# Four-stage Flamingo layer pair on 8 cores: contexts and value weights loaded ahead of the streams, new engine orders

**Profile.** The page is one execution under the profiler, slowest core; times in us unless marked ns, Lnnn a source line. Parts: engine busy times, 40 slices in busy tenths (PEclk is TensorE's granted clock), DMA queues, the critical chain, the costliest instruction groups (busy, mean ns, idle before and its releaser), DMA issues.

```text
span 126.7 us, 3590 instructions; the slowest of 8 cores (125.5 to 126.7 us)
## 1 busy us (share of the span) xinstructions
PE 116.5 (92%) x1264; PEld 97.2 (77%) x1264; DVE 99.4 (78%) x321; ACT 56.1 (44%) x152; POOL 38.7 (31%) x77
## 2 busy tenths in 40 slices
PE   6977999999999989999999998899996999979891
PEld 6866998998888768776878877687785988667660
DVE  0345999579989996989895999798897979994671
ACT  4011092375520136110717646364575688539800
POOL 0226789500192016000718601706080001000240
PEclk9999988888999999999999999999999999999999
DMA  3999999999810000000000000000000000000022
GB/s 82 202 278 294 302 321 319 359 349 357 287 59 5 0 3 5 0 0 0 5 5 0 0 5 0 5 3 0 0 5 0 0 5 10 0 0 5 0 83 83
DMA packets 3185, 10.89 MB, mean 86 GB/s; under 512 B 352, under 2 KB 1120, under 8 KB 2912
## 3 DMA queue, kind: packets, MB, share of 16 engines
q1 hardware_dynamic: 3168, 10.67, 27.1%
HBM read 10.14 MB, written 0.52 MB: 84 GB/s over the span
## 4 chain that ended last, share of the span: by engine, by line
PE 65%; DVE 14%; issue 8%; DMA 7%; SPq 2%; DVEq 1%; POOL 1%; ACT 0%
PE bank L950 40%; PE bank L983 7%; DMA held<-data 7%; PE bank L993 6%; PE bank L1010 6%; DVE held L760 3%; PE bank L955 3%; PE bank L1000 2%; SPq L319 2%; PE bank L1123 1%; DVE held L606 1%; DVE b_wt L738 1%; DVE e_ty L788 1%; DVEq L301 1%; DVE e_smx L767 1%
## 5 line engine op out<-in xcount | busy, mean ns | idle before, releaser
L452 ACT ACTIVATE held<-bank 128x512 f32<-128x512 f32 x32 | 16.7, 607 | 11.0 <-PE bank L1000 10.8
L760 DVE SCALAR_TENSOR_TENSOR held<-bank,b_wt,held 128x256 f32<-128x256 f32 x32 | 15.3, 480 | 1.5 <-PE bank L950 0.2
L950 PE MATMUL bank<-held 128*128 128x128 f32 (+1 forms) x80 | 13.5, 315 | 1.5 <-DMA held<-data 1.5
L950 PEld LDWEIGHTS bank<-held 128*128 128x128 f32 x80 | 11.5, 204 | 2.2 <-DMA held<-data 1.8
L950 PE MATMUL bank<-we_h,b_th 128*128 128x512 f32 x32 | 11.6, 445 | 0.0
L950 PE MATMUL bank<-we_h,b_tl 128*128 128x512 f32 x32 | 10.2, 398 | 0.0
L767 DVE TENSOR_REDUCE c_smx<-bank 128x4 f32<-128x512 f32 x16 | 10.1, 680 | 0.1
L950 PE MATMUL bank<-we_l,b_th 128*128 128x512 f32 x32 | 10.1, 397 | 0.0
L767 DVE TENSOR_REDUCE e_smx<-bank 128x4 f32<-128x512 f32 x16 | 10.0, 679 | 0.1
L942 DVE SCALAR_TENSOR_TENSOR d_wx<-held,d_e 128x512 f32 x12 | 8.7, 741 | 1.8 <-issue 0.9
L950 PE MATMUL bank<-d_t,d_wx 128*128 128x128 f32 x64 | 8.9, 284 | 0.0
(11 more groups left out here) (168 smaller groups left out, 273.6 us busy)
## 6 DMA issues: line engine op xcount, KB each, us to landing
held<-data SPq DMA_DIRECT2D x1, 3072.0 KB, 26.2
held<-data SPq DMA_DIRECT2D x4, 512.0 KB, 11.7
held<-data SPq DMA_DIRECT2D x5, 256.0 KB, 9.1
held<-data SPq DMA_DIRECT2D x3, 384.0 KB, 8.7
held<-data SPq DMA_DIRECT2D x1, 1024.0 KB, 16.0
held<-data SPq DMA_DIRECT2D x1, 640.0 KB, 27.1
out<-e_out SPq DMA_DIRECT2D x4, 128.0 KB, 1.7
held<-data SPq DMA_DIRECT2D x1, 320.0 KB, 6.0
```

Source lines behind the costliest of these rows:

```text
L452: nc.scalar.activation(pt[s][g][:, :, :], tiles(psum(f"{s}_u{g}", t)), ACT.Exp).then_inc(sem[f"{s}_u.free"], 1)
L760: nc.vector.scalar_tensor_tensor(stream[t], psum(s[:4], t)[:, i * D:(i + 1) * D], b_wt[now][:, e:e + 1], stream[t], ALU.mult, ALU.add).the ...
L950: return nc.tensor.matmul(dst, lhs, rhs, start=k == 0, stop=k == last)
```

**Starting point.**

- time, median of 3 runs: 128.86 us (128.62 to 128.88)
- profiled execution, its own time: 128.5 us
- span of its slowest core: 126.7 us (cores 125.5 to 126.7)
- granted clock, die 0 / die 1: 0.977 / 0.993
- PE busy: 116.5 us (92%), 1264 products
- VectorE busy: 99.4 us (78%)
- ScalarE / GpSimd busy: 56.1 us (44%) / 38.7 us (31%)

**Computes.**

```python
x = x + tanh(g_xattn[0]) * L0_xattn(layernorm(x), ctx, ctx)   # stage a: retention, decay mask
x = x + tanh(g_ffn[0])   * L0_ffn(layernorm(x))               # stage b: 8 experts, top 2
x = x + tanh(g_xattn[1]) * L1_xattn(ctx, layernorm(x), ctx)   # stage c: 16 heads
x = x + tanh(g_ffn[1])   * L1_ffn(layernorm(x))               # stages d, e: mixed projections, 16 heads
# x: (32, 128, 256) f32, ctx: (32, 128, 256) f32

def L0_xattn(query, key, value, Wq, Wk, Wv):
    q, k, v = query @ Wq.T, key @ Wk.T, value @ Wv.T
    q, k = xpos(q, inverse_scale=False), xpos(k, inverse_scale=True)
    return ((q @ k.T) * decay_mask) @ v
```

**Modification.** The loads are grouped anew and issued in another order. One load `ctx` brings the contexts of batches 1 to 3 together; it and the value weights stand ahead of every x. Columns are float32 of 128 partitions, so 256 columns are 128 KB.

| load, before | KB | sum | load, after | KB | sum |
|---|---|---|---|---|---|
| x0 | 193 | 193 | ctx0 (ctxt0, wk0) | 384 | 384 |
| ctx0 (ctxt0, wk0) | 384 | 577 | v (wv0) | 256 | 640 |
| x1 (x1, ctxt1, decay) | 320 | 897 | ctx (ctxt1 to 3) | 384 | 1024 |
| turn | 173 | 1070 | x0 | 193 | 1217 |
| x2 (x2, ctxt2) | 256 | 1326 | x1 (x1, x2) | 256 | 1473 |
| q (wq0, turn_q) | 384 | 1710 | turn | 173 | 1646 |
| x3 (x3, ctxt3) | 256 | 1966 | x3 | 128 | 1774 |
| v (wv0) | 256 | 2222 | q (wq0, turn_q, decay) | 448 | 2222 |

PE begins with two `idle` steps in place of six, and takes `a_k.0 a_v.0 a_k.1 a_v.1 a_k.2` ahead of the first transposes. One `idle` step stands in the middle of its list and one at its end. All four compute engines get new orders, some steps go from VectorE to GpSimd or back, and every bank is given anew.

```diff
 "pe":
-  idle.0 idle.1 idle.2 idle.3 idle.4 idle.5 a_k.0 a_tr.0 a_k.1 a_k.2 a_tr.1 a_q.0 a_q.1 a_k.3 a_r.0 a_v.0 a_v.1 a_r.1 a_tr.2
-  a_tr.3 a_o.0 a_o.1 a_q.2 a_v.2 a_v.3 a_q.3 c_k.0 b_tr.0 b_tr.1 c_k.1 b_g.0 b_g.1 c_k.2 a_r.2 a_r.3 b_m1.0 a_o.2 a_o.3 b_w.0
+  idle.0 idle.1 a_k.0 a_v.0 a_k.1 a_v.1 a_k.2 a_tr.0 a_v.2 a_tr.1 a_q.0 a_q.1 a_k.3 a_r.0 a_tr.2 a_v.3 a_r.1 a_tr.3 a_o.0
+  a_o.1 a_q.2 a_q.3 c_k.0 c_k.1 c_k.2 a_r.2 b_tr.0 b_tr.1 a_r.3 b_g.0 b_g.1 a_o.2 a_o.3 b_m2.0 b_m0.0 b_w.0 b_w.1 b_m1.0
...
+  c_ub.3 d_tr.1 c_o.2 d_h.1 d_v.0 c_v.3 idle.2 d_lg.1 d_k.0 d_q.0 d_tr.2 c_o.3 d_h.2 d_q.1 e_s.0 d_k.1 d_lg.2 d_tr.3 d_v.1
...
+  e_ua.2 e_ub.2 d_v.3 e_ua.3 e_mt.3 e_v.2 e_ub.3 e_o.0 e_o.1 e_v.3 e_o.2 e_b.3 e_o.3 idle.3
 "dve":
-  warm.0 a_st.0 a_ag.0 a_nm.0 a_st.1 a_ag.1 a_k.0 a_st.2 a_nm.1 a_ag.2 a_k.1 a_st.3 a_q.0 a_ag.3 a_qa.0 a_q.1 a_nm.2 a_qa.1
-  a_k.2 a_ka.2 a_r.0 a_r.1 a_k.3 a_o.0 a_o.1 b_st.0 b_st.1 a_q.2 b_ag.0 b_ag.1 we_lo1.0 b_nm.0 a_qa.2 b_nm.1 a_q.3 b_lo.0
+  warm.0 a_st.0 a_ag.0 a_st.1 a_ag.1 a_nm.0 a_k.0 a_nm.1 a_st.2 a_ka.0 a_ag.2 a_k.1 a_st.3 a_ag.3 a_q.0 a_qa.0 a_nm.2 a_q.1
+  a_r.0 a_qa.1 a_k.2 a_r.1 a_o.0 a_o.1 b_st.0 b_st.1 b_ag.0 b_ag.1 a_q.2 a_qa.2 a_k.3 a_ka.3 a_q.3 we_lo1.0 a_qa.3 we_lo2.0
...
 "sp":
-  in_x0.0 in_ctx0.0 in_x1.0 in_turn.0 in_x2.0 in_q.0 in_x3.0 in_v.0 in_we0.0 in_we1.0 in_q1.0 in_we2.0 in_k1.0 in_vp.0
-  in_we3.0 in_rows.0 in_mix.0 in_c1.0 e_out.0 e_out.1 e_out.2 e_out.3
+  in_ctx0.0 in_v.0 in_ctx.0 in_x0.0 in_x1.0 in_turn.0 in_x3.0 in_q.0 in_we0.0 in_we2.0 in_rows.0 in_k1.0 in_we1.0 in_we3.0
+  in_mix.0 in_vp.0 e_out.0 e_out.1 e_out.2 e_out.3
...
 BANK = {
-    "idle": "7 7 7 7 7 7", "a_k": "0 2 3 7", "a_tr": "1 4 5 6", "a_q": "5 6 1 5", "a_r": "1 4 5 0", "a_v": "0 2 4 2",
+    "idle": "7 7 2 3", "a_k": "0 2 4 2", "a_v": "1 3 6 3", "a_tr": "5 7 1 5", "a_q": "0 5 4 0", "a_r": "7 0 1 2", "a_o": "7 1 4 1",
...
```

More of the change, by code:

```diff
@@ L40 @@
     "ctx0": [("ctxt0", KT * P), ("wk0", KT * D)],
+    "ctx": [("ctxt1", KT * P), ("ctxt2", KT * P), ("ctxt3", KT * P)],
     "x0": [("x0", D), ("ident", P), ("eps", 2)],
@@ L44 @@
         E0), ("wgate", KT * E0), ("scales", 3), ("pick", GH)],
-    "q": [("wq0", KT * D), ("turn_q", 2 * P)],
-    "x1": [("x1", D), ("ctxt1", KT * P), ("decay", P)],
+    "q": [("wq0", KT * D), ("turn_q", 2 * P), ("decay", P)],
+    "x1": [("x1", D), ("x2", D)],
+    "x3": [("x3", D)],
     "k1": [("wk1", KT * D)],
-    "x2": [("x2", D), ("ctxt2", KT * P)],
     "we0": [("we0", KT * 2 * D)],
     "we1": [("we1", KT * 2 * D)],
-    "x3": [("x3", D), ("ctxt3", KT * P)],
     "we2": [("we2", KT * 2 * D)],
@@ L54 @@
     "rows": [("be", D), ("bc1", D), ("bo", D)],
[L55 to L58, removed]
+    "vp": [("wq1", KT * D), ("vp0", H * BLK), ("vp1", H * BLK), ("vp2", H * BLK), ("vp3", H * BLK)],
+    "mix": [("wc1", KT * D), ("wh", KT * P), ("wo", KT * D), ("wx", E1 * 3 * KT * D)],
 }
@@ L66 @@
     "pe": """
-        idle.0 idle.1 idle.2 idle.3 idle.4 idle.5 a_k.0 a_tr.0 a_k.1 a_k.2 a_tr.1 a_q.0 a_q.1 a_k.3 a_r.0 a_v.0 a_v.1 a_r.1 a_tr.2
-        a_tr.3 a_o.0 a_o.1 a_q.2 a_v.2 a_v.3 a_q.3 c_k.0 b_tr.0 b_tr.1 c_k.1 b_g.0 b_g.1 c_k.2 a_r.2 a_r.3 b_m1.0 a_o.2 a_o.3 b_w.0
-        b_w.1 b_m0.0 b_be.0 b_be.1 b_m2.0 b_m3.0 b_tr.2 b_tr.3 b_m0.1 b_g.2 b_g.3 b_m2.1 b_m1.1 b_m1.2 b_m3.1 c_tr.0 b_w.2 b_m0.2
-        c_q.0 b_w.3 b_be.2 b_m2.2 c_s.0 c_tr.1 b_be.3 b_m1.3 c_q.1 b_m3.2 c_s.1 c_mt.0 b_m0.3 c_ua.0 c_ub.0 b_m2.3 c_mt.1 b_m3.3
@@ new lines @@
+        a_o.1 a_q.2 a_q.3 c_k.0 c_k.1 c_k.2 a_r.2 b_tr.0 b_tr.1 a_r.3 b_g.0 b_g.1 a_o.2 a_o.3 b_m2.0 b_m0.0 b_w.0 b_w.1 b_m1.0
+        b_tr.2 b_be.0 b_tr.3 b_m3.0 b_g.2 b_g.3 b_m0.1 b_be.1 b_m1.1 b_m2.1 b_m3.1 b_m0.2 b_w.2 b_m1.2 b_be.2 c_tr.0 b_m2.2 c_q.0
+        b_m3.2 c_tr.1 c_s.0 c_q.1 b_w.3 b_m0.3 c_s.1 c_mt.0 b_m1.3 c_ua.0 b_be.3 c_ub.0 b_m2.3 b_m3.3 c_v.0 c_mt.1 c_tr.2 c_ua.1
+        c_ub.1 c_q.2 c_o.0 c_tr.3 c_s.2 c_k.3 c_q.3 c_v.1 d_tr.0 c_mt.2 c_s.3 c_ua.2 c_ub.2 d_h.0 c_o.1 d_lg.0 c_v.2 c_mt.3 c_ua.3
@@ L75 @@
+        c_ub.3 d_tr.1 c_o.2 d_h.1 d_v.0 c_v.3 idle.2 d_lg.1 d_k.0 d_q.0 d_tr.2 c_o.3 d_h.2 d_q.1 e_s.0 d_k.1 d_lg.2 d_tr.3 d_v.1
+        e_s.1 e_mt.0 d_h.3 e_ua.0 e_ub.0 d_k.2 d_lg.3 d_q.2 e_ua.1 e_mt.1 e_v.0 e_ub.1 d_k.3 e_s.2 d_q.3 e_v.1 d_v.2 e_mt.2 e_s.3
+        e_ua.2 e_ub.2 d_v.3 e_ua.3 e_mt.3 e_v.2 e_ub.3 e_o.0 e_o.1 e_v.3 e_o.2 e_b.3 e_o.3 idle.3
     """,
     "act": """
-        a_tr.0 a_tr.1 a_v.0 we_hi0.0 a_v.1 a_tr.2 gates.0 we_hi1.0 a_tr.3 a_v.2 a_v.3 b_tr.0 b_tr.1 b_hi.0 we_hi2.0 c_k.0 b_e.0
@@ L78 @@
[L78 to L81, removed]
@@ L82 @@
-        e_p0.2 e_p1.2 e_p2.2 e_mt.3 e_p3.2 e_yb.0 e_yb.1 d_v.3 e_p0.3 e_p1.3 e_p2.3 e_p3.3 e_yb.2
+        a_tr.0 a_tr.1 gates.0 a_v.0 a_v.1 we_hi0.0 a_tr.2 a_tr.3 a_v.2 we_hi1.0 a_v.3 we_hi2.0 b_tr.0 b_tr.1 b_hi.0 b_hi.1 b_e.0
+        b_e.1 we_hi3.0 c_k.0 b_w.0 b_w.1 c_k.1 b_tr.2 b_tr.3 b_hi.2 c_k.2 b_e.2 b_e.3 b_w.2 c_tr.0 b_hi.3 c_q.0 c_tr.1 b_w.3 c_q.1
+        c_mt.0 c_p0.0 c_p1.0 c_p2.0 c_p3.0 c_mt.1 c_tr.2 c_p0.1 c_p1.1 c_q.2 c_p2.1 c_tr.3 c_p3.1 c_k.3 c_q.3 c_mt.2 d_tr.0 c_p0.2
+        c_p1.2 c_p2.2 c_p3.2 d_e.0 c_mt.3 c_p0.3 d_tr.1 c_p1.3 c_p2.3 c_p3.3 d_e.1 d_k.0 d_tr.2 d_q.0 d_q.1 d_v.0 d_k.1 d_v.1 d_e.2
@@ L83 @@
+        d_tr.3 e_mt.0 e_p0.0 e_p1.0 e_p2.0 e_p3.0 d_q.2 d_e.3 e_mt.1 d_k.2 e_p0.1 e_p1.1 e_p2.1 e_p3.1 d_k.3 d_q.3 d_v.2 e_mt.2
+        e_p0.2 e_p1.2 e_p2.2 d_v.3 e_p3.2 e_mt.3 e_yb.0 e_yb.1 e_p0.3 e_p1.3 e_p2.3 e_p3.3 e_yb.2
     """,
     "dve": """
-        warm.0 a_st.0 a_ag.0 a_nm.0 a_st.1 a_ag.1 a_k.0 a_st.2 a_nm.1 a_ag.2 a_k.1 a_st.3 a_q.0 a_ag.3 a_qa.0 a_q.1 a_nm.2 a_qa.1
-        a_k.2 a_ka.2 a_r.0 a_r.1 a_k.3 a_o.0 a_o.1 b_st.0 b_st.1 a_q.2 b_ag.0 b_ag.1 we_lo1.0 b_nm.0 a_qa.2 b_nm.1 a_q.3 b_lo.0
@@ L87 @@
[L87 to L98, removed]
@@ L99 @@
-        d_w0.3 e_z0.0 d_w1.3 d_c2.2 d_c1.3 d_w2.3 d_b0.3 d_b1.3 e_z1.0 e_m0.2 e_m1.2 e_m2.2 e_m3.2 e_z0.1 e_mh.2 e_ml.2 e_m0.3
-        e_m1.3 e_m2.3 e_m3.3 d_c2.3 e_mh.3 e_ml.3 e_z1.1 e_z3.0 e_z2.1 e_z3.1 e_z0.2 e_z1.2 e_z3.2 e_o.0 e_o.1 e_z0.3 e_z1.3 e_z2.3
-        e_z3.3 e_o.2 e_o.3
+        warm.0 a_st.0 a_ag.0 a_st.1 a_ag.1 a_nm.0 a_k.0 a_nm.1 a_st.2 a_ka.0 a_ag.2 a_k.1 a_st.3 a_ag.3 a_q.0 a_qa.0 a_nm.2 a_q.1
+        a_r.0 a_qa.1 a_k.2 a_r.1 a_o.0 a_o.1 b_st.0 b_st.1 b_ag.0 b_ag.1 a_q.2 a_qa.2 a_k.3 a_ka.3 a_q.3 we_lo1.0 a_qa.3 we_lo2.0
@@ new lines @@
+        a_r.2 b_lo.0 b_g0.0 a_r.3 b_g1.0 b_g0.1 a_o.2 a_o.3 b_g1.1 b_g2.0 b_g2.1 b_g3.0 b_g4.0 b_g3.1 b_g4.1 b_st.2 b_st.3 b_w0.0
+        b_ag.2 b_w1.0 b_w0.1 b_w1.1 b_ag.3 b_w2.0 b_w2.1 we_lo3.0 b_lo.1 b_nm.2 b_nm.3 b_be.0 b_m0a.0 b_m0b.0 b_m1a.0 b_m1b.0
+        setup.0 b_m2a.0 b_g0.2 b_m2b.0 b_m3a.0 b_g1.2 b_g0.3 b_g2.2 b_g1.3 b_be.1 b_g3.2 b_g2.3 b_g3.3 b_g4.2 b_lo.2 b_w0.2 b_w1.2
+        b_m3b.0 b_m0a.1 b_g4.3 b_m0b.1 c_st.0 b_m1a.1 b_m1b.1 b_w2.2 c_ag.0 b_m2a.1 b_m2b.1 c_nm.0 b_m3a.1 b_m3b.1 c_st.1 c_ag.1
@@ new lines @@
+        b_be.2 b_m0a.2 setup_rows.0 b_m0b.2 b_m1a.2 b_m1b.2 b_m2a.2 b_w0.3 b_w1.3 b_m2b.2 b_m3a.2 b_m3b.2 b_w2.3 c_st.2 c_m0.0
+        c_m1.0 c_m2.0 c_m3.0 c_mh.0 c_ml.0 c_m0.1 c_m1.1 c_m2.1 c_m3.1 b_be.3 b_m0a.3 c_mh.1 c_ag.2 b_m0b.3 c_ml.1 b_m1a.3 b_m1b.3
+        b_m2a.3 b_m2b.3 b_m3a.3 b_m3b.3 c_z0.0 c_st.3 c_z1.0 c_ag.3 c_z2.0 c_z3.0 c_nm.3 c_o.0 d_st.0 d_ag.0 c_m0.2 c_m1.2 c_m2.2
+        c_m3.2 c_mh.2 c_ml.2 c_z0.1 c_z1.1 c_m0.3 c_z3.1 c_m1.3 c_m2.3 c_m3.3 d_h.0 d_hb.0 c_o.1 d_st.1 c_mh.3 d_g0.0 d_ag.1 c_ml.3
@@ new lines @@
+        d_g1.0 d_g2.0 c_z0.2 d_w0.0 c_z1.2 d_w1.0 c_z2.2 d_w2.0 c_z3.2 d_i.0 d_c2.0 d_c0.0 c_o.2 d_h.1 d_st.2 d_b0.0 d_ag.2 d_hb.1
+        d_c1.0 c_z0.3 d_g0.1 d_b1.0 d_g1.1 c_z1.3 d_g2.1 c_z2.3 d_w0.1 c_z3.3 d_w1.1 d_i.1 d_c0.1 d_w2.1 d_b0.1 c_o.3 d_h.2 d_st.3
+        d_b1.1 d_ag.3 d_c1.1 d_hb.2 d_c2.1 e_m0.0 e_m1.0 d_g0.2 e_m2.0 e_m3.0 d_g1.2 e_mh.0 d_g2.2 e_ml.0 d_i.2 e_m0.1 d_c1.2 d_w0.2
+        d_c0.2 d_w1.2 d_h.3 d_b0.2 d_hb.3 e_m1.1 e_m2.1 d_g0.3 d_w2.2 e_m3.1 d_b1.2 e_mh.1 d_g1.3 e_ml.1 d_g2.3 d_i.3 d_c1.3 d_c0.3
@@ L102 @@
+        d_w0.3 e_z0.0 d_c2.2 d_w1.3 d_w2.3 d_b0.3 d_b1.3 e_z1.0 e_m0.2 e_m1.2 e_m2.2 e_m3.2 e_mh.2 e_ml.2 e_z0.1 d_c2.3 e_z1.1
+        e_m0.3 e_m1.3 e_m2.3 e_m3.3 e_z3.0 e_z2.1 e_mh.3 e_ml.3 e_z3.1 e_z0.2 e_z1.2 e_z3.2 e_o.0 e_o.1 e_z0.3 e_z1.3 e_z2.3 e_z3.3
+        e_o.2 e_o.3
     """,
     "pool": """
-        a_ve.0 a_rs.0 a_ve.1 a_rs.1 a_ka.0 a_ka.1 fill.0 a_ve.2 a_ve.3 a_rs.2 a_rs.3 a_nm.3 we_lo0.0 a_ka.3 b_ve.0 b_ve.1 b_rs.0
-        b_rs.1 a_qa.3 b_ve.2 b_ve.3 b_rs.2 b_rs.3 select.0 c_ve.0 c_rs.0 c_ve.1 c_rs.1 c_nm.1 c_ve.2 c_rs.2 c_nm.2 c_xb.0
@@ L106 @@
-        c_ve.3 c_rs.3 c_nm.3 c_xb.1 d_xb.0 d_ve.0 d_rs.0 c_xb.2 c_xb.3 d_ve.1 d_rs.1 d_nm.1 d_ve.2 d_rs.2 d_nm.2 d_ve.3 d_rs.3
-        d_nm.3 d_xb.1 e_z2.0 e_z2.2 d_xb.2 d_xb.3
+        fill.0 a_ve.0 a_rs.0 a_ve.1 a_rs.1 a_ve.2 a_ka.1 a_ve.3 a_rs.2 a_rs.3 a_nm.3 we_lo0.0 a_ka.2 b_ve.0 b_ve.1 b_rs.0 b_nm.0
+        b_rs.1 b_nm.1 b_ve.2 b_ve.3 b_rs.2 b_rs.3 c_ve.0 c_rs.0 select.0 c_ve.1 c_rs.1 c_nm.1 b_lo.3 c_ve.2 c_rs.2 c_nm.2 c_xb.0
```

(8 more changed lines are left out.)

**Outcome.** New time over old: 1.0103, so slower.

| | before | after |
|---|---|---|
| time, median of 4 runs | 128.74 us (128.55 to 128.88) | 129.76 us (129.70 to 130.11) |
| ratio, 95% interval | | 1.0103 [1.0085, 1.0121] |
| profiled execution, its own time | 128.5 us | 129.76 us |
| span of its slowest core | 126.7 us (125.5 to 126.7) | 128.0 us (126.5 to 128.0) |
| granted clock, die 0 / die 1 | 0.977 / 0.993 | 0.981 / 0.978 |

A forecast was written before the change was run, and what follows sets the result against it. Loads set the pace before PE's unbroken busy stretch from 20 to 40 us, through which earlier work should carry. Sum: 128.86 - 1.2 (front) + 0.3 (VectorE's lag) = 128.0 us, range 126.5 to 129.3.

The forecast's parts named there:

- the lead in PE work: Front: PE starts 1.6 us earlier, both query products done near 15.4 us against 16.65 with values; gains 1.2 us.
- at the same rate: Front loads: query weights, behind 2,222 KB instead of 1,710 (landed at 11.77 us), land near 13.3 us.
- should carry through: PE, busy without a break from 20 to 40 us: useful work that starts earlier keeps its gain.
- the 0.3 us for VectorE's lag: VectorE starts 6 us late, nearly 3 us behind at batch 1's last score input; 0.3 us added to the sum.
- No saving in itself: Kernel start: six idle steps end 0.38 us before the first load lands, so dropping four saves nothing in itself.
- The strongest way to a slower time: Near 20 to 30 us: half VectorE's lag stays, starving PE, or clock 0.81 lasts longer; 129.5 us; slower overall 0.24.
- The new orders of the later stages: Later stages: could not be costed, given nothing, with about 1 us either way.

**Why the prediction was wrong.**

It forecast 128.0 us, a gain of 0.9 us; the kernel went to 129.76, outside the range that ended at 129.3.

**The main cause.** The slower time comes from the new front, that is the first loads, the idle steps and the engines' orders up to the second output product of stage a. It starts the chain norm, transpose, query, score, output of stage a late. It puts the load of x0 behind 1,024 KB of contexts and weights, and it has PE do three value products ahead of the first query product. The first query product moved from 11.0 to 12.8 us (medians of the cores), the first statistics of stage b from 18.5 to 19.9, the last output sum from 123.0 to 124.7. With the old front (its loads, six idle steps and orders) put back ahead of the otherwise changed kernel, the time went from 129.86 to 126.99 us on one chip, 0.995 of the kernel before. The new loads alone, in the kernel before, cost 3.5%, with PE waiting 3.9 us for the normalised x0; removing four idle steps alone cost 0.6%. In the changed kernel PE's own products fill most of that wait: on the first chip six of eight cores never waited for the norm of x0, the two others 0.4 and 0.8 us. The whole change cost 1.0% on the first chip and 1.8% on the second: its new orders take in about half of what its loads cost, as far as figures of different chips can be set against each other.

- **Right: the lead in PE work.** The prediction had PE start 1.6 us earlier, and after the query products 1.2 us ahead of what it had done before, values included. It started 1.9 us earlier (medians, 6.4 to 4.5 us). On core 1 both query products were done at 14.7 us, with three value products in front; before they were done at 13.8 without them. With the prediction's 0.95 us for each value product that is a lead of 1.9 us. One term of it was off: the query weights were to land near 13.3 us "at the same rate", but the rows it used (1,133 KB between 6.57 and 11.77 us) give 14.1 us, and PE used the weights from 12.5 to 13.2 us on, with no wait recorded for their load.
- **The step that failed: that this lead "should carry through", since PE was busy without a break from 20 to 40 us before the change.** Products that depend on the context alone can be done at any time, and before they filled PE while the chain through x went on. Done first, they leave nothing to fill with. PE then waited 0.7 us for a norm of stage b, 0.7 for the expert weights' tile and 0.5 for the next norm, on core 1, 1.9 us in all, as much as the lead. On the second chip the first of these waits alone was 1.7 us. A fully busy engine in the profile before was an engine with fillers, not one that set the pace alone.
- **Mis-sized: the 0.3 us for VectorE's lag.** The prediction had VectorE nearly 3 us behind at the last score input of batch 1, and all but 0.3 us of it made up. It was 1.8 us behind there (medians, 15.0 to 16.8 us). The stage-b statistics were 1.4 us late, and hardly any of that was made up: the end came 1.7 us late. The cause named was wrong, too. With 3 us of work taken off VectorE these statistics did not start sooner (19.8 us against 19.5). They follow the query products, which PE started late.
- **Missed: what the idle steps did.** "No saving in itself" was true, but they also brought PE to full clock before the first real product. By shape, the 128-column products of the changed kernel, core 1, in 4 to 8 us and then in 9.6 to 12 us (busy us, mean ns):

```profile
L950 PE MATMUL bank<-held 128*128 128x128 f32 x8 | 2.0, 437 | 1.5 <-DMA held<-data 1.5
```

```profile
L950 PE MATMUL bank<-held 128*128 128x128 f32 x11 | 1.6, 282 | 0.0
```

  437 ns is the half clock of 1.2 GHz, and 282 ns is full clock. This is read from the durations, as the clock row of the page shows full clock in both stretches. What ties them to it: with the new loads alone, core 2 had a granted clock of 0.50 from 10.2 to 16.8 us, and there such products took 421 ns. The prediction priced the early products at full clock from rows that the idle steps had warmed. The Trainium skill, "TensorE: Matmul & The Clock Gate", section "What's actually happening", says that an idle array runs at 1.2 GHz and goes to full rate, 2.4 GHz, once it has been busy; the trace agrees in the direction (437 ns for the first products after PE had idled, 282 ns for later ones). It is the smaller part: 0.6% alone in the kernel before, and idle steps added to the changed kernel brought nothing that can be measured (1.019 against 1.018).
- **Near as a rival, for another reason.** The strongest way to a slower time was VectorE's 3 us lag leaving PE starved for expert inputs near 30 us, or the clock of 0.81 lasting longer, at 129.5 us. PE was starved, from 26 us on, but by the late chain and not by VectorE's load. The clock stayed at 0.81 for 13 to 15 us in place of 5 on die 1, for 12 to 13 us in place of 15 on die 0, and fell to 0.50 for 3.4 us on one core of each die; how much of the 1.0 us on that chip is clock, no run separates.
- **The new orders of the later stages**, given nothing, are worth a gain of 0.5% (ratio 0.9951 [0.9913, 0.9989]) behind the old front, together with the new order of the later loads.

Not shown: how the late x0, the value products ahead of the queries and the half clock share the 1.8 us by which the query products moved. With two more idle steps in the changed kernel they still came at 12.3 us, and then six of eight cores waited for the norm of x0, 0.6 us at most. The query weights, too, come behind 2,222 KB of loads in place of 1,710. PE's new order behind the old loads was not measured.

**What to carry to other kernels.**

Count a reordering by the first result of the longest chain, not by the work an engine has done: work that depends on nothing late is worth most as a filler, and moving it to the front takes the filler away. Load first what starts the longest chain, even if the busiest engine then starts 2 us later, and put what depends on nothing late where that engine would otherwise wait. When dummy products are dropped, price the first real ones at half clock.

**What the runs showed of the hardware.**

- **A GpSimd operation takes about 1 us longer beside a weight split on VectorE, which reads two inputs in SBUF.** The norm of 128x256 took 1.32 us on GpSimd, and 2.40 us when VectorE's weight split (1.22 us) began 0.04 us after it; the power of 128x1 took 0.56 us alone and 1.58 us when it began 0.07 us behind a split of 1.23 us. The same norm takes 0.41 us on VectorE. The Trainium skill, "SBUF — State Buffer", section "SBUF: two separate sides", says that such a VectorE operation and a GpSimd operation that reads SBUF exclude each other for a whole instruction. It also says that whichever starts first has the shared port to itself. These rows agree in that GpSimd's lengthens by about the other's time (1.08 and 1.02 us against 1.22 and 1.23). They differ in who goes first: by the recorded starts GpSimd's norm began ahead, and still VectorE's split stayed at 1.22 us.
- **A wait of PE was followed by a stretch at half clock on some cores, and the slowest core sets the time.** In the changed kernel on the second chip PE waited 1.7 us at 24.4 us; three of eight cores then had 3.4 us at 0.50 and ended at 126.8 to 127.9 us, the others at 126.1 to 126.7. With the old front back, PE's longest wait in stage b was 0.7 us, and in ten executions no core's mean clock was below 0.998 (a stretch of 3.4 us at half clock makes it 0.987). In the kernel before, one core had such a stretch in 3 of 13 executions, on either of two chips. With the loads alone changed, PE waited 3.9 us for x near 8 us and every core had 3.4 to 6.8 us at half clock.
- **The same change has a different size on another chip** (1.010 and 1.018). On the first, the granted clock was 0.81 for 5 to 15 us: 24 of PE's products ahead of the wait for stage b's norm took 3.4 us in place of 2.8, and the wait was 0.7 us in place of 1.7. So PE's slower products hid part of that wait.
